# Products with the values ahead of the next scores on TensorE, in a windowed-attention sweep

**Profile.** The page is one execution under the profiler, slowest core; times in us unless marked ns, Lnnn a source line. Parts: engine busy times, 40 slices in busy tenths (PEclk is TensorE's granted clock), DMA queues, the critical chain, the costliest instruction groups (busy, mean ns, idle before and its releaser), DMA issues.

```text
span 665.5 us, 17280 instructions
## 1 busy us (share of the span) xinstructions
PE 552.5 (83%) x5621; PEld 461.9 (69%) x5622; DVE 454.7 (68%) x1584; ACT 331.4 (50%) x768; POOL 192.4 (29%) x246
## 2 busy tenths in 40 slices
PE   4699998898898897898898886877799898898991
PEld 3477876676776676676776754866687777777891
DVE  6467887696687686796686573577766665664793
ACT  3467665464475464564463443242366666655330
POOL 4301121321221311321211211240045454555363
PEclk9699998897899898997897996799999999999997
DMA  8200011121112112120101103156545444442896
GB/s 281 100 4 4 34 52 43 65 73 45 66 41 75 66 45 70 67 67 26 66 14 57 66 26 137 64 168 190 198 122 136 137 122 144 127 137 87 290 356 209
DMA packets 46802, 67.79 MB, mean 102 GB/s; under 512 B 9996, under 2 KB 37007, under 8 KB 46736
## 3 DMA queue, kind: packets, MB, share of 16 engines
q1 hardware_dynamic: 38192, 42.72, 21.1%
q0 software_dynamic: 6528, 16.86, 7.0%
q10 hardware_dynamic: 2016, 7.34, 3.5%
HBM read 35.75 MB, written 31.66 MB: 101 GB/s over the span
## 4 chain that ended last, share of the span: by engine, by line
PE 56%; DVE 19%; another core or an unknown queue 8%; ACT 6%; issue 4%; DMA 3%; POOL 2%; SPq 0%; ACTq 0%; POOLq 0%; DVEq 0%
PE ps L492 30%; PE ps L551 6%; DVE rmax L1065 5%; PE ps L566 4%; PE ps L773 2%; PE ps L579 2%; PE ps L546 2%; PE ps L587 2%; PE ps L615 2%; PE ps L561 2%; DMA bd<-y_rows 1%; PE ps L790 1%; DVE xs L1250 1%; DVE z L1055 1%
## 5 line engine op out<-in xcount | busy, mean ns | idle before, releaser
L492 PE MATMUL ps<-wF,wA 128*128 x648 | 108.2, 305 | 12.1 <-DVE wA L1375 10.3
L492 PEld LDWEIGHTS ps<-wF,wA 128*128 128x128 f32 x648 | 87.0, 191 | 23.8 <-issue 21.2
L876 ACT ACTIVATE probs<-ps 128x1024 f32<-128x1024 f32 x64 | 65.6, 1025 | 75.3 <-PE ps L566 75.3
L474 POOL DMA_INDIRECT y_rows<-vm,dest x72 | 70.0, 972 | 98.0 <-ACT vm L1017 61.6
L1065 DVE TRANSPOSE_TENSOR_REDUCE rmax<-ps 128x32 f32<-128x1024 f32 x64 | 79.7, 1246 | 24.8 <-PE ps L551 24.4
L445 POOL DMA_INDIRECT z_slots<-z,slot x64 | 63.4, 990 | 111.3 <-DVE slot L1162 96.7
L404 POOL TENSOR_TENSOR rstd<-mv,epsb 128x2 f32<-128x2 f32 x32 | 7.1, 222 | 232.2 <-DVE mv L1050 232.1
L551 PE MATMUL ps<-bd,kT 64*128 64x256 f32 x512 | 69.9, 395 | 0.0
L882 ACT COPY pvs<-ps 128x256 f32<-128x256 f32 x64 | 23.8, 372 | 80.8 <-remote 51.1
L492 PE MATMUL ps<-yT,wA 128*128 128x256 f32 x384 | 61.6, 300 | 1.5 <-DVE yT L1040 1.5
L1375 DVE TENSOR_TENSOR wA<-ps,wA 128x256 fp32r<-128x256 f32 x72 | 30.4, 422 | 44.2 <-ACT wA L983 38.8
(11 more groups left out here) (173 smaller groups left out, 1206.9 us busy)
## 6 DMA issues: line engine op xcount, KB each, us to landing
kT<-z_slots SPq DMA_DIRECT2D x72, 129.0 KB
zT_scratch<-zT SPq DMA_DIRECT2D x16, 512.0 KB
bd<-y_rows SPq DMA_DIRECT2D x32, 256.0 KB, 4.9
xs<-x SPq DMA_DIRECT2D x8, 512.0 KB, 8.8
out<-xs SPq DMA_DIRECT2D x16, 256.0 KB, 4.6
wraw_of<-wffn SPq DMA_DIRECT2D x10, 384.0 KB, 3.4
wA<-zT_scratch ACTq DMA_DIRECT2D x7, 512.0 KB, 5.8
yT<-zT_scratch ACTq DMA_DIRECT2D x5, 512.0 KB
```

What stands on the lines that cost most here:

```text
L474: eng.indirect_dma_start(y_rows, bass.IndirectOffsetOnAxis(ap=dest[:, m:m + 1], axis=0), yo[:, m, :], None, bounds_check=K * T - 1, oob_is ...
L492: mm = eng.matmul(out, lhsT(a), rhs(b), start=start and n == 0, stop=stop and n == 2, skip_group_check=skip)
L876: eng.activation(probs[:, n % 2, :], S[n % 2].rearrange("p a c -> p (a c)"), ACT.Exp, scale=HD ** -0.5).then_inc(s_P, 1)
```

**Starting point.**

| | before |
|---|---|
| median of 3 runs | 669.19 us (667.1 to 670.35) |
| profiled execution, its own time | 667.27 us |
| its span | 665.5 us |
| busy: TensorE / VectorE / ScalarE / GpSimd | 552.5 / 454.7 / 331.4 / 192.4 us |
| mean granted TensorE clock | 0.932 of full speed |
| chain that ended last: TensorE / VectorE / unknown queue / ScalarE | 56% / 19% / 8% / 6% |

**Reference program.**

```python
def local_causal_bias(seq_len, window_size, dtype):
    i = jnp.arange(seq_len)[:, None]
    j = jnp.arange(seq_len)[None, :]
    allowed = (j <= i) & (j > i - window_size)
    ...
scores = jnp.einsum('bhqd,bhkd->bhqk', q, k) * scale + bias
attn = jax.nn.softmax(scores, axis=-1)
out = jnp.einsum('bhqk,bhkd->bhqd', attn, v)
...
x = x + _L0_attn_ref(_layernorm(x, axis=-1), L0_attn_Wq, L0_attn_Wk, L0_attn_Wv, L0_attn_Wo)
x = x + _L0_ffn_ref(_layernorm(x, axis=-1), ...)
```

**Change tried.** In `step` on TensorE the products of block b-1 with the values, and the wait for the values that belongs to them, stand in front of the scores of block b+1 instead of behind them.

```diff
                         n2, par2 = (n + 1) % BPG, par if n < BPG - 1 else 1 - par
+                        if n == 1:
+                            eng.wait_ge(s_v, g + 1)
+                        if old or n:
+                            pv_of(b - 1, 1 - par if n == 0 else par, (n - 1) % BPG, old or n > 1)
                         if ahead or n < BPG - 1:
                             if n == BPG - 1:
                                 eng.wait_ge(s_bd, g + 2)
...
                             scores_of(b + 1, par2, n2, mask_first if first else window_mask)
-                        if n == 1:
-                            eng.wait_ge(s_v, g + 1)
-                        if old or n:
-                            pv_of(b - 1, 1 - par if n == 0 else par, (n - 1) % BPG, old or n > 1)
                         if ahead and n < 3:
                             (q_of, k_of, v_of)[n](g + 1, (0,))
```

**Effect.** New time over old: 1.098, so slower.

The changed kernel takes 730.87 us (median of 10 runs, 724.72 to 736.96), the kernel before 664.00 us in its 10 runs: 1.098 times as long, 95% interval 1.093 to 1.103. The prediction was 677 us, with a range of 668.5 to 683.

The account below looks back on a forecast made before the run. It took the VectorE chain through the maxima, started late by later scores, as the cost: about 0.7 us in some 14 of 16 groups, 9.8 us, cut to 8 us over 669.19 us, giving 677.0 us, range 668.5 to 683.0 us.

Parts of the forecast that it names:

- No wait is taken away on TensorE, both pieces wait for the same exponentials and only their order changes: On TensorE, products of b-1 end earlier and scores of b+1 later by 0.58 us on the chain; no wait removed.
- The earlier products bring little: Their copy is already hidden behind the projection chunk ahead of the transpose that needs it, so little gain; no size given.
- In the fourth block the later scores move the whole VectorE chain, by 0.5 to 0.58 us: VectorE starts the maxima at once when scores end, 233.67 us; the chain until 240.23 us moves 0.5 to 0.58 us.
- In the first block nothing is added: First block of a group: VectorE is itself the late one, so later scores add nothing.
- In the second block about 0.2 us: Scores end at 218.39 instead of 217.81 us, maxima at about 219.7 us; their transpose waits about 0.2 us.
- In the third block ScalarE's wait for an unknown queue hides the delay: Third block of a group: ScalarE's wait of 3.79 us for an unknown queue hides the delay of the scores.
- The sum, 0.7 us a group: About 0.7 us in each of some 14 of 16 groups, 9.8 us, cut to 8 us for early slack.
- The rival, that the 3.79 us pause swallows each delay: ScalarE's arrival doesn't set the pause's end, so time stays at 669 us; chance within half a per cent 0.24.

**Why the prediction was wrong.**

Forecast were 8 us more (677 us, 668.5 to 683); measured were 66.9 us more (664.00 to 730.87). The direction was right, the size was not. The main cause is that the old order covered two latencies with TensorE's own work and the new one covers neither. Taken away from the changed kernel one after the other, each makes about half of the loss:

1. **The wait for the transposed outputs.** The products may not overwrite their PSUM bank before VectorE has read the transposed outputs of the block before theirs. With the new order and the outputs in another bank, so that this wait falls away ("the order alone" below), the kernel took 697.02 us instead of 730.87.
2. **The maxima come last.** With that wait gone the new order still costs 34.7 us (697.02 against 662.33 us in the old order with the same bank). With maxima over half of the scores, 0.715 us instead of 1.250 us each, the two orders take the same: 650.76 us in the new and 650.37 us in the old one.

Point by point:

- *No wait is taken away on TensorE, both pieces wait for the same exponentials and only their order changes.* This step failed first, and with the wait that it leaves out 33.9 of the 66.9 us go. The products have a second wait, which was in the code and not in the argument. Before, the scores (0.86 to 1.33 us on the chain) stood between the outputs' transpose and the products and covered the way through ScalarE (0.27 us) and VectorE (0.29 us) and the gaps between them: TensorE waited 2.7 us in 3 places. At the head of the block it waits 59.9 us in 62 places, nearly 1 us per block. The wait is needed because the products go over the very columns that VectorE reads. The Trainium skill, page "PSUM — Partial Sum Buffer", section "PSUM bank collisions raise a hardware error", asks for more than that: engines have to be kept apart by bank and quadrant, not by address, so that other columns of the same bank would not do. No run here tried other columns or shows the error; what the wait costs is in the rows.
- *The earlier products bring little.* Right, though not because their copy was hidden: TensorE waited 34.0 us for it in 17 places before. With the order alone that wait was 33.7 us, against 35.8 us in the old order with the same bank. In the changed kernel it fell to 20.5 us, but it fell to 25.7 us also where only the wait for the outputs was put ahead of the scores in the old order.
- *In the fourth block the later scores move the whole VectorE chain, by 0.5 to 0.58 us.* Borne out: with the order alone TensorE waited 0.55 us for the maxima there, where it hadn't waited in the group read before.
- *In the first block nothing is added.* Right: 0.24 us, and 0.29 us before.
- *In the second block about 0.2 us.* Too small: 0.45 us. VectorE also reads the places of the rows (L1147) after the maxima, and the transpose of the maxima waits for that as well, a term that the forecast left out.
- *In the third block ScalarE's wait for an unknown queue hides the delay.* Wrong. With the order alone TensorE waited 0.55 us there. Before, VectorE took the maxima during that pause (from 223.54 us, while ScalarE stood until 226.84 us) and was done when it ended. With later scores VectorE is held until its end too (43.2 us in 13 places with the order alone), and its 1.25 us come after it.
- *The sum, 0.7 us a group.* Too small. The waits for the maxima with the order alone come to 1.79 us in one group (0.55 + 0.24 + 0.45 + 0.55), in all 20.8 us more than in the old order with the same bank. TensorE's busy time, which had no term in the sum, adds 15.0 us with the same 5,621 matmuls; with half maxima both terms go.
- *The rival, that the 3.79 us pause swallows each delay.* It did not: the pause is 3.70 us after, 3.82 us before, and starts later. In all 13 places its end lies 5.8 to 5.9 us behind the start of GpSimd's first scatter of the group before, and 5.7 us after. That scatter waits for VectorE's places (L1162), which follow the maxima of the second block, so late maxima move the pause as well. What makes the pause stays open.

The two parts also raise each other. The same wait, put ahead of the scores in the old order ("the wait alone" below), cost only 16.3 us (682.57 against 666.26 us), though TensorE idled 54.2 us for it: the products behind the scores still covered the maxima, and TensorE got back 15.9 us of busy time at a higher clock. On top of the new order it cost 33.9 us (697.02 to 730.87). With half maxima, where the order is free, the changed kernel still lies 38.8 us above the same kernel with the old order and the outputs in another bank (689.12 against 650.37 us). Part of the difference is in the profiles: in the new order the wait gives back next to nothing of TensorE's busy time (559.8 us without it and 562.9 with it; with half maxima 538.5 and 536.5). Why it doesn't, and what the rest is, wasn't tried.

The medians between one transpose of the maxima and the next (starts of L561 in the timeline, over nine groups) show where it went, in us; the change adds time in every block; the wait alone adds some in the first two rows and takes some off in the others:

| from the maxima of block (numbered from 0) | before | wait alone | order alone | changed |
|---|---|---|---|---|
| 0 to 1 | 5.11 | 5.46 | 5.29 | 5.95 |
| 1 to 2 | 5.32 | 5.79 | 5.94 | 6.52 |
| 2 to 3 | 8.32 | 8.23 | 8.84 | 8.75 |
| 3 to 0 of the next group | 6.48 | 6.09 | 6.95 | 7.44 |

**What to carry to other kernels.**

Before a piece of work is moved forward on an engine, list every wait inside it, not only the one that it shares with its neighbour: a wait that costs next to nothing (2.7 us) where it stands may be covered by just the work that it is moved ahead of. Then ask what the moved piece itself covered: the products, 0.65 us long, stood between the scores and the transpose of their maxima, and without them VectorE's 1.25 us were no longer hidden. Where a shared buffer makes the wait, another place for one of the two can take it away: here another bank was worth 0.5% in the old order and 34 us in the new.

**What was unexpected of the hardware.**

A wait can pay for part of itself through TensorE's clock. The windows of the kernel before (window: length, busy us and instructions of TensorE, its weight loads, VectorE, ScalarE, GpSimd, then granted clock, DMA share, GB/s), in the third block of a group, ahead of and behind its pause:

```profile
220.00:224.00 4.00, 3.97 (x59) 3.23 (x58) 3.50 (x16) 2.40 (x4) 2.39 (x3) 1.00 0.37 141
227.50:233.00 5.50, 5.50 (x26) 4.74 (x27) 3.05 (x12) 2.17 (x4) 0.74 (x2) 0.50 0.02 3
```

and of the kernel that has the wait for the outputs ahead of the scores in the old order, right after the same pause:

```profile
243.00:248.00 5.00, 3.80 (x36) 3.07 (x40) 2.93 (x13) 3.00 (x6) 0.91 (x2) 1.00 0.02 3
```

In the kernel before, TensorE had idled 2.38 us for the copied products, and the granted clock fell from 1.00 to 0.50, the lower of its two levels (1.2 GHz); in the other kernel it had idled 1.72 us there, after an earlier wait of 1.13 us, and kept the full clock (2.4 GHz). Between 100 and 390 us the mean granted clock was 0.92 before and 0.98 with the wait put ahead, and the same matmuls were 552.5 and 536.6 us of busy time in all. In the new order the clock gave less back: 0.92 without the wait and 0.93 with it.

In 13 of the 16 groups ScalarE stops, mostly for 3.3 to 4.0 us, for something that the trace calls remote or unknown, in all eight kernels; GpSimd's scatters of rows run in the same stretch. What it waits for is open, and wasn't tried.
